# Two mixtures of experts in a graph network: the first with nodes and tokens in groups between shared pairs, the second with bfloat16 slot tables and weights loaded beside the mean

### What is the reference?

```python
def reference(x, src, dst, ...):
    x = x + gat_gat(_layernorm(x), src, dst, ...)         # two graph attention layers, 50,000 edges
    x = x + ffn0(_layernorm(x), ...)
    x = x + mean_graph(_layernorm(x), src, dst, ...)       # x@W1.T + b1 + mean over edges @ W2.T + b2
    x = x + ffn1(_layernorm(x), ...)
    return x                                               # (3125, 256) float32

def ffn0(x):                                               # D=256, F=1024, 8 experts
    shared = gelu(x @ W1s + b1s) @ W2s + b2s               # every token
    rw = softmax(x @ Wr)                                   # 2 of 8 experts, weights scaled to sum 1
    h = gelu(einsum('bsd,edf->bsef', x, W1p) + b1p)
    priv = einsum('bsef,efd->bsed', h, W2p) + b2p
    return shared + sum over the chosen experts of weight * priv

def ffn1(x):                                               # D=256, F=512, 16 experts
    vals, idx = top_k(x @ gate_w + gate_b, 2)
    h = relu(einsum('bsh,ehf->bsef', x, w1) + b1)
    expert_out = einsum('bsef,efh->bseh', h, w2) + b2
    y = x + sum over idx of softmax(vals) * expert_out
    return layernorm(y) * gamma + beta
```

### Which lines change?

In the first mixture the node tiles are done in four groups (4, 6, 7 and 8 tiles): merge, normalize, token rows, router; one group stands ahead of each of the first four shared pairs. The shared weights are loaded as soon as the last attention product is done; the experts' first weights are loaded behind the token rows' stores and no longer ahead of them. The shared hidden units go through three PSUM banks instead of four. The ranking steps stand two pairs later. GpSimd places four columns with each expert tile instead of three, and so 183 ahead of the first gather instead of 235.

In both mixtures the tables that turn ranks into slots are bfloat16 instead of float32; the token number goes as two small numbers (tile column, row) in a table of twice the width, and the product starts once a fifth of `to_row` is there. The row of experts by tile is written in step 2 instead of step 6.

In the second mixture router, first biases and half of the second weights are loaded beside the mean, the other half right after its last product; the second weights are waited for at the first second product and no longer ahead of the tiles.

```diff

```

More of the change, by code:

```diff
@@ L120, in build @@
     HOOK = 2
+    NODES = [range(0, 4), range(4, 10), range(10, 17), range(17, NT)]
+    NNG = len(NODES)
+    LOGIT_BANK, HID_BANKS = 5, 3
+    PAIR_PART = 10
     SUM_BANKS = (6, 7, 3, 1)
@@ L322, in items_vector @@
         v.tensor_scalar(valid_row, iota_item[:, 0:1], float(LAST), None, ALU.is_lt).then_inc(vec_set, 1)
-        for k in range(2):
-            vo(v.tensor_scalar(pair_base[:, k:k + 1], iota_item[:, 0:1], 1.0 + k * NT * P, None, ALU.add))
+        vo(v.tensor_scalar(row_count, iota_item[:, 0:1], 1.0, None, ALU.add))
         v.wait_ge(firsts_landed, 16)
@@ L941, in gat_vector @@
         vo.wait()
[L942 to L953, removed]
-                vo.wait(hidden_step[1, j - 1])
[L955 to L959, removed]
+        if layer == 0:
+            for j in range(NT):
+                if j % MERGE == 0:
+                    hidden_merge(v, range(j, min(NT, j + MERGE)))
+                    merged_step[0] = vo.n
+                hidden_step[0, j] = hidden_vector(v, j)
@@ new lines, in hidden_merge, with hidden_vector, nodes_vector @@
+    def hidden_merge(v, nodes):
+        at = slice(nodes[0] * ROW, (nodes[-1] + 1) * ROW)
+        vo(v.tensor_tensor(acc_flat[:, at], acc_flat[:, at], spare_flat[:, at], ALU.add))
+        vo.wait()
+    def hidden_vector(v, j):
+        return vo(v.tensor_tensor(hidden[:, j, :].rearrange("p (h d) -> p h d", h=H),
+                                  acc[:, j, :].rearrange("p (h d) -> p h d", h=H)[:, :, 0:HD],
+                                  spread(r_den[:, j, :], 2, HD), ALU.mult))
+    def nodes_vector(v, n, rows):
+        nodes, added, last = NODES[n], {}, NODES[n][-1]
+        if n == 0:
+            v.wait_ge(x_back_landed, 32)
+        hidden_merge(v, nodes)
+        for j in range(nodes[0], last + 3):
+            if j <= last:
+                hidden_step[1, j] = hidden_vector(v, j)
+            if nodes[0] < j <= last + 1:
+                vo.wait(hidden_step[1, j - 1])
+                added[j - 1] = vo(v.tensor_tensor(hidden[:, j - 1, :], hidden[:, j - 1, :], bias, ALU.add))
+            if j >= nodes[0] + 2:
+                vo.wait(added[j - 2])
@@ L960, in gat_vector @@
                 v.scalar_tensor_tensor(x[:, j - 2, :], hidden[:, j - 2, :], 0.0, x[:, j - 2, :], ALU.max,
                                        ALU.add).then_inc(x_ready, 1)
+                next(rows, None)
+                next(rows, None)
+        for _ in rows:
+            pass
+        for j in nodes:
+            v.wait_ge(x_ready, j + 1)
+            vo(v.bn_stats(stats[:, j, :], x[:, j, :]))
+        vo.wait()
+        for j in nodes:
+            vo(v.bn_aggr(mean_var[:, j, :], stats[:, j, :]))
@@ new lines, in nodes_vector, with token_rows_vector @@
+        vo.wait()
+        part = slice(nodes[0], last + 1)
+        v.tensor_scalar(rstd[:, part], mean_var[:, part, 1], EPS, None, ALU.add).then_inc(var_ready, 1)
+    def token_rows_vector(v, n):
+        nodes = NODES[n]
+        part = slice(nodes[0], nodes[-1] + 1)
+        v.wait_ge(root_ready, LN_FIRST + n + 1)
+        vo(v.reciprocal(rstd[:, part], rstd[:, part]))
+        vo.wait()
+        for j in nodes:
+            if j >= 4:
+                v.wait_ge(token_turned, 2 * (j - 3))
+                v.wait_ge(token_landed[j % 4], 16 * slot_count(0, j - 4, 4))
+            ln_row(v, spaces[0].tok[:, j % 4, :], j).then_inc(token_row, 1)
+            yield
+        if n == 0:
+            for c in range(2):
+                shared_turn_vector(v, c)
+                yield
@@ L1300, in expert_space, with slots @@
     def expert_space(layer, base, w1):
+        def slots():
+            return arena.take(MT, dtype=I32)[0:1, :], arena.take(MT, dtype=U32), arena.take(MT, dtype=U32)
         m = Place()
@@ L1305, in expert_space @@
         arena.used = base
[L1306 to L1311, removed]
-        if layer == 0:
-            arena.used = now_at
+        if layer == 0:
+            m.w1 = arena.take(n_exp, K, F)
+            w2_at = arena.used
+            m.w2 = arena.take(n_exp, FC, D)
+            m.b1 = arena.take(n_exp, FC)
+            m.tile_row, m.slot_token, m.slot_place = slots()
+            now_at = arena.used
+            assert now_at >= hidden_end
@@ L1322, in expert_space @@
-        m.slot_token = arena.take(MT, dtype=U32)
-        m.slot_place = arena.take(MT, dtype=U32)
-        m.slot_f = arena.take(2, MT)
+            m.b2s = arena.take(D)
+            m.wr = arena.take(K, n_exp)
+        else:
+            m.w1 = w1
+            m.wr, m.bias_r, m.b1 = beside_mean
+            arena.used = w2_next_at
+            m.w2 = arena.take(n_exp, FC, D)
+            arena.used = base
+            m.tile_row, m.slot_token, m.slot_place = slots()
+        m.pair_w = arena.take(2, NT)
@@ L1325, in expert_space @@
+        m.slot_f = arena.take(2, MT)
+        route_at = w2_at if layer == 0 else arena.used
+        if layer == 1:
+            m.w1_now = arena.take(2, K, F)
+        m.b2 = arena.take(n_exp, D)
         work_at = arena.used
         m.rows = arena.take(4, D)
-        m.rows_T = arena.take(2, K, 2 * P)
+        m.rows_T = arena.take(2, K, 2 * P if layer == 0 else P)
         m.hid_s = arena.take(FC, 2 * P) if layer == 0 else None
-        arena.used = w2_at
+        m.tok, m.tok_T = m.rows, m.rows_T[:, :, :, 0:P]
@@ L1331, in expert_space @@
+        if layer == 0:
+            arena.used = base
+            m.tok, m.tok_T = arena.take(4, D), arena.take(2, K, P)
+        arena.used = route_at
         m.logits = arena.take(NT, n_exp)
         m.hit = arena.take(2, NT, n_exp)
-        m.probs = arena.take(NT, n_exp)
+        m.probs = arena.take(NT, n_exp) if layer == 0 else None
         m.tmp = arena.take(NT, n_exp)
-        m.one = arena.take(4, NT)
         member = arena.take(2 * NT, n_exp, dtype=BF16)
@@ L1338, in expert_space @@
         work = arena.take(2, 512)
+        ranked, arena.used = arena.used, route_at
+        m.to_row = arena.take(2 * NT, P, dtype=BF16)
+        arena.used = max(arena.used, ranked)
+        m.one = arena.take(4, NT)
         small = arena.take(4, n_exp)
@@ L1342, in expert_space @@
         m.pos = arena.take(2 * NT)
-        m.bias_r = arena.take(n_exp)
         m.pos_i = arena.take(2 * NT, dtype=I32)
         m.at_tile, m.at_row = arena.take(2 * NT), arena.take(2 * NT)
[L1346 to L1349, removed]
+        m.to_tile = arena.take(2 * NT, ntiles, dtype=BF16)
+        m.to_pair = arena.take(2 * NT, 2 * ntiles, dtype=BF16)
+        route_end = arena.used
         m.member = member
@@ L1386, in build @@
     r_cnt = arena.take(NT)
+    w2_next_at = arena.words - EX[1] * (FF[1] // P) * D
+    W2_HALF = EX[1] // 2
+    assert arena.used <= w2_next_at
+    arena.used = w2_next_at
+    g_ring = arena.take(16, D + 2)
+    wa = arena.take(2, K, D)
+    g_hot = arena.take(2 * G, P)
+    s_dst_i = arena.take(NI, dtype=I32)
+    s_dst_f = arena.take(NI)
+    s_dst = arena.take(NI, dtype=U32)
+    s_loc = arena.take(NI)
     sorted_value = s_dst_f
+    assert arena.used <= arena.words - (EX[1] - W2_HALF) * (FF[1] // P) * D
     spaces = [expert_space(0, 0, None), expert_space(1, after_w1, w1_next)]
@@ L1472, in experts_sync @@
         if layer == 0:
-            q.wait_ge(x_ready, NT)
+            shared_sync(q)
         else:
[L1475 to L1491, removed]
+            q.wait_ge(n_sums_psum, NI)
+            w2_next_sync(q, range(0, W2_HALF))
         for j in range(NT):
@@ L1494, in experts_sync @@
             q.wait_ge(token_row, layer * NT + j + 1)
-            q.dma_start(token_rows[layer][j * P:j * P + n, :], m.rows[0:n, j % 4, :]).then_inc(token_landed[j % 4], 16)
+            q.dma_start(token_rows[layer][j * P:j * P + n, :], m.tok[0:n, j % 4, :]).then_inc(token_landed[j % 4], 16)
+        if layer == 0:
+            for j in range(NT - 4, NT):
+                q.wait_ge(token_landed[j % 4], 16 * slot_count(0, j, 4))
+            q.wait_ge(x_ready, NT)
+            q.wait_ge(router_psum, NT)
+            for e in range(n_exp):
+                q.dma_start(m.w1[:, e, :, :], w1[e].rearrange("(k p) f -> p k f", p=P)).then_inc(w1_landed, 16)
+            q.dma_start(m.b2_flat, b2.rearrange("e d -> (e d)").partition_broadcast(P)).then_inc(bias_landed, 16)
+            with nc.allow_non_contiguous_dma(reason="the first biases, one column per 128 units"):
+                for e in range(n_exp):
+                    q.dma_start(m.b1[:, e, :], b1[e].rearrange("(c p) -> p c", p=P)).then_inc(bias_landed, 16)
         q.wait_ge(tiles_ready, layer + 1)
@@ L1503, in experts_sync, with router_next_sync, w2_next_sync, shared_sync @@
         q.wait_ge(mask_ready, layer + 1)
-        for e in range(n_exp):
-            q.dma_start(m.w2[:, e, :, :], w2[e].rearrange("(c p) d -> p c d", p=P)).then_inc(w2_landed, 16)
+        if layer == 0:
+            for e in range(n_exp):
```

(88 more changed lines are left out.)

141 lines of the change are left out of this document (73 added, 68 removed).

### What did one profiled run look like?

How to read it: one execution, slowest core, us unless ns; L and a number is a source line. 1 busy time by engine, 2 the same in 40 slices (tenths; PEclk the granted TensorE clock), 3 DMA queues, 4 the chain that set the end, 5 groups by cost and what they waited for, 6 DMA issues and landing times.

```text
span 3083.9 us, 39842 instructions
## 1 busy us (share of the span) xinstructions
PE 2164.9 (70%) x10662; PEld 1737.9 (56%) x10662; DVE 1739.8 (56%) x4149; ACT 1100.4 (36%) x2938; POOL 2011.7 (65%) x1998
## 2 busy tenths in 40 slices
PE   4477777765777778459999999716565557449990
PEld 3255555544555555348889999714343335449990
DVE  7678987884777777932322222355554444614337
ACT  1576556644566666222233333320000001103333
POOL 1777767714777777777777777447777773018655
PEclk9678877777777777659999999959987877559995
DMA  5445455524455555160311111273333333242225
GB/s 131 127 130 131 126 120 135 133 71 125 129 132 136 134 135 134 27 194 1 96 38 39 39 38 37 69 236 107 103 103 103 103 104 55 70 123 71 73 63 167
DMA packets 211596, 315.03 MB, mean 102 GB/s; under 512 B 65826, under 2 KB 157045, under 8 KB 211093
## 3 DMA queue, kind: packets, MB, share of 16 engines
q0 software_dynamic: 84048, 198.89, 24.0%
q1 hardware_dynamic: 126342, 113.20, 12.4%
q10 hardware_dynamic: 990, 0.41, 0.1%
HBM read 276.44 MB, written 36.29 MB: 101 GB/s over the span
## 4 chain that ended last, share of the span: by engine, by line
PE 26%; POOL 19%; issue 6%; DMA 4%; DVE 3%; SPq 1%; ACT 0%; DVEq 0%; POOLq 0%
PE bank L1703 10%; PE bank L1792 10%; POOL arena L2067 9%; POOL sorted_places L1287 8%; PE bank L2125 3%; DMA arena<-norm_table,arena 2%; PE bank L1780 1%; PE bank L2092 1%; POOL arena L673 1%; PE bank L1724 1%; DMA arena<-pair_rows 1%; SPq L1505 1%; PE bank L1678 0%; DVE x_nodes L2298 0%; SPq L1486 0%
## 5 line engine op out<-in xcount | busy, mean ns | idle before, releaser
L673 POOL DMA_INDIRECT arena<-table,arena x830 | 811.6, 978 | 347.9 <-issue 234.4
L811 PE MATMUL bank<-arena 128*128 128x264 f32 x1660 | 613.3, 517 | 180.7 <-DVE arena L1009 105.4
L811 PEld LDWEIGHTS bank<-arena 128*128 128x128 f32 x1660 | 383.8, 250 | 293.2 <-issue 84.0
L1287 POOL DMA_INDIRECT sorted_places<-edge_value,edge_place x391 | 433.7, 1109 | 119.1 <-issue 119.1
L2067 POOL DMA_INDIRECT arena<-norm_table,arena x415 | 404.0, 973 | 138.2 <-issue 119.5
L2125 PE MATMUL bank<-arena 128*128 128x258 f32 x830 | 271.2, 483 | 180.7 <-DMA arena<-norm_table,arena 178.6
L1619 ACT ACTIVATE arena<-bank,arena 128x128 f32<-128x128 f32 x704 | 201.5, 369 | 389.5 <-PE bank L1703 389.5
L1703 PE MATMUL bank<-arena 128*128 128x128 f32 x2816 | 336.7, 276 | 0.2 <-DVE arena L1997 0.2
L2125 PEld LDWEIGHTS bank<-arena 128*128 128x128 f32 x830 | 187.8, 237 | 257.3 <-DMA arena<-norm_table,arena 222.2
L1009 DVE TENSOR_TENSOR arena<-arena,bank 128x264 f32 x830 | 313.2, 422 | 28.3 <-PE bank L811 23.5
L2220 DVE TENSOR_TENSOR arena<-arena,bank 128x258 f32 x415 | 175.8, 424 | 270.2 <-PE bank L2125 237.2
(11 more groups left out here) (314 smaller groups left out, 3170.6 us busy)
## 6 DMA issues: line engine op xcount, KB each, us to landing
arena<-local_rows SPq DMA_DIRECT2D x206, 128.0 KB, 3.1
arena<-in_L_ffn_w SPq DMA_DIRECT2D x32, 512.0 KB, 8.7
arena<-table,arena POOLq DMA_INDIRECT x830, 3.2
arena<-pair_rows SPq DMA_DIRECT2D x48, 256.0 KB, 4.4
arena<-in_L_ffn_W1p SPq DMA_DIRECT2D x8, 1024.0 KB, 16.3
arena<-in_L_ffn_W2p SPq DMA_DIRECT2D x8, 1024.0 KB, 12.5
arena<-norm_table,arena POOLq DMA_INDIRECT x415
table<-arena SPq DMA_DIRECT2D x48, 132.0 KB, 1.9
```

The costliest lines, as they stand in the source:

```text
L673: g_.indirect_dma_start(out=ring[:, c % (RING * G), :], out_offset=None, in_=tables[layer], in_offset=bass.IndirectOffsetOnAxis(ap=item_sr ...
L811: p.matmul(bank[SUM_BANKS[i % 4]][:, 0:ROW], sum_hot[:, (g % 3) * G + k, :], ring[:, i % (RING * G), :], start=True, stop=True).then_inc(s ...
L1287: g.indirect_dma_start(out=sorted_places, out_offset=bass.IndirectOffsetOnAxis(ap=edge_at[0:n, c:c + 1], axis=0), in_=edge_value[0:n, c:c ...
```

### How fast was the old version?

| what | value |
|---|---|
| three runs, median | 3081.66 us (3077.65 to 3081.97) |
| the profiled execution, its own time | 3085.65 us |
| its span | 3083.9 us |
| busy: PE, DVE, ACT, GpSimd | 70%, 56%, 36%, 65% |
| 1578 to 2000 us (58 expert tiles of the first mixture) | PE 408.92 of 422, GpSimd 305.81 in 267 instructions, granted clock 0.99 |
| 1340 to 1420 us (tokens, first shared pairs) | PE 67.96 of 80, granted clock 0.74 |
| 2680 to 2702 us (slot tables of the second mixture) | PE 0 of 22, DVE 21.21 |
| 2726 to 2766 us | PE 2.50 of 40, GpSimd 6.28, DMA busy share 0.84, 223 GB/s |
| 2766 to 3003 us (64 expert tiles of the second mixture) | PE 237.00 of 237 |
| chain of waits, share of the span | PE 26%, GpSimd 19%, issue 6%, DMA 4%, DVE 3% |
| lines on it | PE L1703 10%, PE L1792 10%, GpSimd L2067 9%, GpSimd L1287 8% |

### Did it help?

Run time went down by 2.2%.

The changed kernel takes 3012.65 us, the median of four runs (3010.43 to 3023.38), against 3081.81 us for the kernel before (3077.65 to 3083.3). The ratio is 0.9781, 95% interval 0.9766 to 0.9796: 2.2% faster, 69 us. The profiled execution of the changed kernel took 3023.38 us, the slowest of the four, and that of the kernel before 3085.65 us; so the two profiles lie 62 us apart and not 69.

What follows compares the result with a forecast made beforehand. The prediction took the kernel to be bound by a different engine in each stage. From 3081.7 us it took 22 for the first mixture and 55 for the second, added 4 for loads during the mean: 3009 us, range 2982 to 3036.

Steps and rivals of the forecast that it cites:

- The tiles start some 52 us earlier: First mixture, ahead of the tile loop: pairs and token products end near 1520, placements near 1507, tiles start 52 us earlier.
- the stall of 27 us behind a token store: First mixture, new nodes: the vector engine, starting at 1276, stands 27 us behind a token store.
- TensorE loses about 30: First mixture's tile loop: a lag of about 53 us over 52 tiles, some 22 hidden by gathers issued ahead.
- The price of a tile: First mixture's tile loop: a fourth placement takes GpSimd from 6.95 to about 8.3 us a tile, against TensorE's 7.26.
- 17 us less: Second mixture: tables need about 17 us, a bfloat16 product of a few microseconds mostly behind them; 17 us less.
- 34 us less: Second mixture: with weights already there, the first tile follows the slots by some 4 us instead of 39.
- "4 us" for a token store behind the bias loads: Second mixture: a token store no longer waits behind bias loads, 4 us less.
- "About 4 us" for the loads beside the mean: Mean: 4 MB more loaded during it, whose gathers stand on the chain of waits, cost about 4 us.
- The slower outcome that the prediction named: Fourth placement unhidden (66 us), shared pairs gain only 10 us, delayed mean gathers wipe out second part; near 3095 us; slower 0.03.

### Why was the prediction right, and where a term was off?

The direction, the time and the order of the parts were right: 3009 us were forecast and 3012.65 measured, and each gain of the sum acts where the prediction put it. The sizes were less good. By the profiles three terms were too favourable, the loop's loss by 9.6 us, the weights by 4.2 and a token store by some 3, and three too unfavourable, the earlier tiles by 5.6 us, the tables by 2.3 and the cost in the mean by at least 1.3. That the total came within 4 us is in part the luck of these errors against each other.

**Main cause.** The second mixture gives most of it: from the last product of the mean to the first expert tile 119.9 us instead of 169.7, 49.8 us less. Two measured parts carry this. With the float32 tables put back alone there, the changed kernel took 3033.5 us instead of 3012.7, and the stretch from the mean to the first tile 20.2 us more. With its second weights loaded after the slots again, it took 3036.6 us and the stretch 22.5 us more; TensorE then stood 31.5 us for them. The other 7 us of the 49.8 agree with the 8.2 us that the row of experts by tile took to memory and back ahead of the weights' loads in the kernel before, a part that was read from the trace and not put back. The first mixture gives the rest, 15 to 18 us net: its first gather is 54.3 us earlier in the profiles (57.6 counted from the start of the node rows), and its tile loop is 39.6 us longer.

**The first mixture is bounded by two engines at once, and only both parts together gain.** GpSimd places the edges of the graph in columns, some ahead of the first gather and the others with the expert tiles. The prediction said that the last shared pair on TensorE (1571.6 us) and GpSimd's placements (1573 us) both set the first gather. Each was then moved alone. The kernel before with four columns per tile instead of three, which frees GpSimd early, took 3120.0 us, slower than before by 1.2%: GpSimd stood 66.0 us in front of the gather, which came 297.4 us behind the node rows as before. The changed kernel with three columns, which leaves TensorE early but GpSimd late, took 3027.6 us: TensorE stood 58.9 us, and the gather came after 294.8 us, against 239.8 with four. In the changed kernel GpSimd stands 7.5 us in front of the gather.

**"The tiles start some 52 us earlier"** held: 54.3 us. Where it comes from was only partly foreseen: the prediction named the stall of 27 us behind a token store and the grouping, and did not price them apart. With only the loads of the experts' first weights moved behind the stores in the kernel before (with four columns), 19.7 us came back; the vector engine still waited 7.69 and 5.15 us for stores. With nearly all nodes in one large group in the changed kernel, the first gather came 30.7 us later. The product of the slots, on TensorE between the pairs, is 8.7 us shorter in bfloat16, which the prediction did not count in this mixture. The first line is of the kernel before with four columns, the second of the changed kernel with one large group; both products last the same without these edits:

```profile
1491.55 11.37 PE L1724 MATMUL bank<-arena 128*128 128x56 f32 x100
```

```profile
1502.13 2.63 PE L1843 MATMUL bank<-arena 128*128 128x112 bf16 x50
```

These three are 59.1 us, against 57.6 measured; the small excess is not taken apart, and no run had the float32 product back in this mixture alone.

**"TensorE loses about 30" in the tile loop is the step that was mis-sized: it loses 39.6 us.** The price of a tile was right: 8.3 us were forecast, and 73 GpSimd instructions in 100 us make 8.2 us for six (a gather, a scatter, four placements), against TensorE's 7.26. Over the 50 tiles with placements (52 were assumed) that is a lag of about 48 us by this stretch; by the 215 instructions in 300 us of 1600 to 1900 it is 8.37 us a tile and 55.6 us in all. So, as an estimate from these rows, the gathers issued ahead hid 8 to 16 us, not 22; no row stood behind the 22. The loops of the six kernels with four columns took 450.1 to 452.1 us, those of the two with three 411.6 and 412.2, whatever else was changed: in these eight the length of the loop follows the number of columns alone. A column taken out of the loop is not gone either, it stands ahead of the first gather again.

**"17 us less" for the tables that turn ranks into slots, with their product,** was 19.3 us: 35.7 to 16.5 from the first table to the copied product. The product now runs in five parts beside the making of the last table, and only its last part of 1.25 us stands behind it. The Trainium skill, "FP8 and Floating Point Precision", section "TensorE Precision Notes", says that true float32 takes four passes through the array; these traces agree in direction: 21.6 us for 50 float32 products of 64 columns in the kernel before, 6.3 us (five parts of 1.25) for 50 bfloat16 products of twice the columns, both at the lower granted clock of 0.50.

**"34 us less" for the weights** was 29.8 us: the first tile follows the copied product by 9.1 us, not by some 4. The gather issued at 2694.39 let TensorE begin at 2701.4, 7 us later; the first gather of the first mixture, issued at 1519.08, took 3.6 us to the same point (1522.68). One load of 2 MB, the second biases spread over the partitions, was issued 0.84 us ahead of it, and from 2694 to 2702 us the DMA engines were 0.84 busy with 328 GB/s. That this load delays the gather is a reading of the trace and not shown; it was not moved in a run. Of the 29.8 us, some 8 belong to the row of experts by tile, which the prediction did not price apart.

**"4 us" for a token store behind the bias loads** came to 0.8 us: from the first token row of the second mixture to its tables it took 54.3 us before and 53.5 after. The wait of 4.54 us for a store is now one of 0.89 us, but the chain of transpose, copy and router product sets the pace there.

**"About 4 us" for the loads beside the mean** was 2.7 us in the two profiles. Over the eight profiles the mean took 606.9 to 611.3 us with half of the second weights loaded beside it and 607.7 to 612.7 us without, so no cost is shown.

In sum: 22 us forecast and 15 to 18 measured for the first mixture, 55 and 49.8 for the second, and the 4 us against it not clear of the spread. The profiles account for 65 us from the node rows on; the other 4 of the medians' 69 are not placed. The slower outcome that the prediction named, near 3095 us, needed the fourth placement unhidden (66 us), bubbles between the groups that leave the pairs a gain of 10 us, and a mean so delayed that the second part is lost. Its number does not follow from these terms: 3081.7 + 66 - 10 makes some 3138 us, and 3095 comes out only with the whole 52 us gained ahead of the loop. None of the three came: the loop lost 39.6 us, the mean was unchanged within its spread, and the bubbles were small (6.26 and 1.44 us in the fourth pair, behind a softmax for the router that changes ScalarE's table twice).

### What carries over to other kernels?

- Where two engines end within a few microseconds of each other ahead of a stage, price and test each move alone: each may measure as next to nothing or as a loss (2 us gained and 38 us lost here), and together as a gain (18 us).
- Background work that is interleaved into a loop is priced by the loop's period: instructions of the issuing engine per iteration, with the time between them, against the period of the engine that should set it. Here it was 8.4 us against 7.26 us. What runs ahead hid less here (8 to 16 us) than was counted on (22).
- When a wait of tens of microseconds is removed, another takes its place (here 9 us for a gather instead of 39 us for weights). Look for it beforehand: what is issued beside the step, and what that step needs next.

### What did the runs show of the hardware that was not expected?

**A GpSimd DMA issue is longer when the vector engine copies weights.** The timeline of the changed kernel:

```profile
1549.18 0.96 POOL L1337 DMA_INDIRECT sorted_places<-edge_value,edge_place  x1 [0.30 <-issue]
1550.44 0.96 POOL L1337 DMA_INDIRECT sorted_places<-edge_value,edge_place  x1 [0.30 <-issue]
1551.70 1.84 POOL L1337 DMA_INDIRECT sorted_places<-edge_value,edge_place  x1 [0.30 <-issue]
1552.19 1.23 DVE L2117 COPY arena<-arena 128x2048 f32 x1
```

A placement takes 0.96 us; the one that a copy of 128x2048 float32 falls into takes 1.84. From 1544 to 1600 us the vector engine makes eight such copies, one for each tile, and each meets one longer issue, a placement, a scatter or a gather of 1.55 to 1.92 us. Without it a tile's six issues would take 6 x 1.26 = 7.6 us, an estimate from these rows, against the 8.2 to 8.4 us measured. The Trainium skill, "SBUF — State Buffer", section "SBUF: two separate sides", says that while the vector engine runs such a copy within SBUF, GpSimd is locked out of a port they share and can't write the descriptors of its DMAs. The trace agrees in time: the long issue ends at 1553.54, 0.12 us behind the copy (1552.19 + 1.23). No run here moved the copy to another engine, so the cause is not shown.

**The granted clock fell while TensorE was busy.** Columns as in the windows above, changed kernel, the end of the third group's token products:

```profile
1340.00:1345.00 5.00, 5.00 (x20) 4.55 (x20) 4.96 (x22) 2.40 (x4) 3.90 (x4) 0.50 0.04 6
```

TensorE was busy for all 5.00 us and for 9.74 of the 10 us from 1335 on, yet the clock is 0.50, the level of 1.2 GHz. What it did before it fell, from 1336.10 on, were transposes and router products of 8 columns. The first half of the next pair then took 9.02 us instead of 7.17, which it took behind the second group's products (1321.75), where the clock had stayed at 1.00. So this group's narrow products cost about 2 us more than their own time, the second group's only 0.1.
